# Attention scores' bias as stacked float16 high and low parts, stored by head group, with constants issued elsewhere

## Chip, cores and metric

The kernel runs on all 8 cores of one Trainium2 chip, with no exchange between cores: each pair of cores works on one batch of 1024 tokens, and each core of the pair produces half of its rows. The metric is the device time in microseconds of the slowest core. The kernel is written engine by engine: each of TensorE (PE), VectorE (DVE), ScalarE (ACT), GpSimd (POOL) and the DMA-issuing SyncE (SP) has its own list of instructions, and semaphores join them. Nothing reorders these lists at run time.

## What is computed

Two macaron layers on x of shape (4, 1024, 256). The change lies in the second layer's attention, with 16 heads of 16 features and relative position terms in queries and keys:

```python
q, k, v = (qkv[0] * scale, qkv[1], qkv[2])
attn = jnp.einsum('bhid,bhjd->bhij', q, k)
rp = _rp_bucket(N)            # clip(j - i, -31, 31) + 31
idx = rp[None, None]
qL = jnp.einsum('bhid,hdm->bhim', q, rpe_k_table)
attn = attn + jnp.take_along_axis(qL, idx, axis=-1)
kL = jnp.einsum('bhjd,hdm->bhjm', k * scale, rpe_q_table)
attn = attn + jnp.swapaxes(jnp.take_along_axis(kL, idx, axis=-1), 2, 3)
attn = jax.nn.softmax(attn, axis=-1)
out = jnp.einsum('bhij,bhjd->bhid', attn, v)
```

The two gathered terms are the bias in what follows. Outside a band of 63 keys around the diagonal they are constant per row and per column; within it they differ from element to element.

## The kernel before

The phases before are a feed-forward block, a local attention and the projections for this attention. Two parts matter here.

**Bias (class `Bias`, L1956).** `Bias.tensor` makes the band part of the bias with small products: eight groups `by_query`, which ScalarE copies out of PSUM (L2023), and then `by_key` blocks of 8 of the 96 key offsets, 12 blocks for each half m of the heads, whose high parts VectorE adds (L2053) and whose low parts ScalarE copies (L2031) and GpSimd adds (L2038). The result `Gt` is float32. `Bias.store(sp, m)` writes one half, 8 heads, to DRAM in four DMAs (L2015); `wait_out` waits for them.

**Attention (`rel_attend`, L2154).** The 16 heads are 4 groups n of 4 heads c. A tile t is 128 queries of one head against all 1024 keys: t = 16 n + 4 I + c, with I the block of queries, 64 tiles in all. There are 32 + 16 steps d; a step handles tiles 2d and 2d+1 and the later stages of older tiles:

- `by_query(t)` on PE: scores of the tile into PSUM `S` or `ST`. Four column groups of 32 queries run side by side, each on 54 rows of features in rows 0 to 53 or 64 to 117, in float16. The last products add the band: `identp` (a permutation, float32) times `Gx`, which SP has loaded from DRAM (`load_bias`, L2272 and L2275).
- `top(t)` on DVE: the row maximum (L2507). `band(t)` on ACT: the exponential of the band (L2449), into `Pb`. Up to tile 17 there are three score buffers, from then on two, so `by_query` of a tile waits for `band` three or two tiles back.
- `turn_band` on PE transposes `Pb` of step d-2 (L2593); ACT (L2455, the first eight) or DVE (L2497) copies it out.
- From step 10 on, `by_key(q)` on PE computes the same scores with keys in the rows, into the single buffer `ST`, for q = 2(d-10) and the one after it; `probabilities(q)` on ACT takes the exponential (L2431). The next `by_key` waits for it. `values` multiplies with V. Shifts for these scores come from the maxima of a whole group by way of SP DMAs (L2260).
- On POOL `store(g)` writes the bands of four tiles to DRAM (L2360), and `lower(u)` sums their lower parts (L2370, L2369) after every second store. `diagonals` on SP loads the stored bands back, sheared, and PE transposes them at steps 12, 14, 20, 22 and so on (L2737).

In a step the order on PE is `turn_band`, `by_key`, `by_query` twice, a turn if there is one, `by_key`, `values`; on ACT `probabilities`, `band`, `probabilities`, `band`. `fill` and `keep_clock` (L80) are products whose results nobody reads. The call order on SP at the start, which sets when each load is issued, is:

```python
load_queries(0)
load_keys(0)
load_queries(1)
load_keys(1, (0,))
bias.store(sp, 0)
load_values(0)
load_windows(0)
...
bias.wait_out(sp, 0)
load_bias(0)
load_keys(1, (1,))
load_bias(1)
bias.store(sp, 1)
```

ACT issues the constant rows of the three buffers of Q and K itself (`constants`, L2407 to L2412, 8 DMAs each): buffer 0 ahead of `bias.scalar`, buffers 1 and 2 behind it.

## Time and profile before

| | us |
|---|---|
| median of 3 runs | 487.34 (487.18 to 489.04) |
| the profiled execution, its own time | 487.53 |
| its span on the slowest core (core 5) | 485.8 |
| spans of the 8 cores | 472.7 to 485.8 |
| TensorE busy in the span | 407.0 (84%) |
| VectorE, ScalarE, GpSimd busy | 325.1, 237.8, 158.7 |

A time of the trace counts from the first instruction of the core's span. In the timeline each row is a start, a duration, the engine, the line, the operation, the tensors (written <- read) and the shapes; "xN" says that N equal instructions in a row were merged; the bracket gives the idle time of the engine before the row and what ended it. "SPq" and "ACTq" are DMA issues. This attention starts at about 270 us on core 5 and its last tile's values end at 461 us; what follows is the closing feed-forward block.

### The profile page before, as it was taken

The page shows a single profiled execution, that of the slowest core. Times are in us where ns is not written, and L with a number is a line of the kernel's source. Part 1 is how long each engine was busy: PE and PEld are TensorE (multiplying, and loading weights), DVE is VectorE, ACT ScalarE, POOL GpSimd, SP SyncE. Part 2 cuts the span into 40 slices and gives each one's busy share as a digit, 9 for nine tenths or more (in the row PEclk, how much of TensorE's full clock was granted, in tenths as well). Part 3 has the DMA queues.
Part 4 walks back from the last instruction along what each step waited for, and adds up shares of the span by engine and source line. Part 5 has one row for each costly group of instructions (what it writes and reads, how often), then busy time and mean ns, then how long its engine had stood idle before and what let it go on. Part 6 is the DMA issues. An engine that isn't in the chain of part 4 may idle for free. (4 is left out here: it accounts for less than half of the span.)

```text
span 485.8 us, 13819 instructions; the slowest of 8 cores (472.7 to 485.8 us)
## 1 busy us (share of the span) xinstructions
PE 407.0 (84%) x5743; PEld 257.2 (53%) x5743; DVE 325.1 (67%) x555; ACT 237.8 (49%) x368; POOL 158.7 (33%) x232
## 2 busy tenths in 40 slices
PE   1999698758889978986799699857699999999966
PEld 1766455333457745644466499524455455554452
DVE  3698874549666667888958548439858887871054
ACT  2798333200655357634231253115566787778722
POOL 3043381000000008911291548515642455334000
PEclk9999889869999999998999899979959999999998
DMA  6700059910300024000014334988571554502001
GB/s 193 242 2 2 0 69 130 130 22 1 87 5 4 1 51 141 0 1 1 1 51 144 105 99 111 168 163 210 150 196 54 145 166 108 137 35 78 3 0 44
DMA packets 50729, 39.49 MB, mean 81 GB/s; under 512 B 29830, under 2 KB 47084, under 8 KB 50604
## 3 DMA queue, kind: packets, MB, share of 16 engines
q1 hardware_dynamic: 48860, 31.91, 30.9%
q0 software_dynamic: 1280, 6.29, 3.3%
q8 instruction: 45, 0.74, 0.6%
q10 hardware_dynamic: 528, 0.42, 0.4%
q14 instruction: 16, 0.13, 0.1%
HBM read 20.37 MB, written 12.93 MB: 69 GB/s over the span
## 5 line engine op out<-in xcount | busy, mean ns | idle before, releaser
L2507 DVE TENSOR_REDUCE a1c_nm<-a1c_S 128x1 f32<-128x1024 f32 x58 | 68.7, 1219 | 20.8 <-PE a1c_S L2561 20.8
L2431 ACT ACTIVATE a1c_PT<-a1c_ST 128x1024 f32<-128x1024 f32 x51 | 52.2, 1023 | 7.8 <-PE a1c_ST L2561 7.8
L1650 POOL TENSOR_SCALAR a1p_edged<-a1p_edged 128x256 f32<-128x256 f32 x1 | 1.6, 1643 | 107.9 <-DMA a1p_blk<-in_blk_dram 107.9
L391 DVE TENSOR_TENSOR f_hlo<-f_h,f_hhi 128x512 f16<-128x512 f32 x32 | 28.5, 896 | 9.4 <-ACT f_hhi L247 9.2
L2449 ACT ACTIVATE a1c_Pb<-a1c_S,a1c_nm 128x192 f32<-128x192 f32 (+1 forms) x58 | 24.0, 415 | 20.3 <-DVE a1c_nm L2507 20.3
L2369 POOL TENSOR_TENSOR a1c_lt<-a1c_lt 128x256 f32<-128x256 f32 (+5 forms) x56 | 31.7, 566 | 4.4
L2561 PE MATMUL a1c_S<-a1c_KR,a1c_Q 54*32 54x512 f16 (+14 forms) x434 | 24.6, 348 | 7.4 <-DMA a1c_Gx<-a_bias 7.0
L241 ACT ACTIVATE f_h<-f_psH,b,a 128x512 f32<-128x512 f32 x32 | 24.8, 774 | 9.8 <-PE f_psH L427 9.7
L446 PE MATMUL f_psY<-sw2T,f_hhi 128*128 128x256 f16 x112 | 26.1, 274 | 3.2 <-DVE f_hlo L391 3.1
L2360 POOL DMA_DIRECT2D a_band<-a1c_Pb x16 | 9.1, 566 | 57.1 <-ACT a1c_Pb L2449 57.1
L427 PE MATMUL f_psH<-f_xhi,sw1T 128*128 128x512 f16 x64 | 25.3, 395 | 1.0 <-DVE f_xlo L296 1.0
L446 PE MATMUL f_psY<-sw2T,f_hlo 128*128 128x256 f16 x112 | 26.0, 272 | 0.0
L2561 PE MATMUL a1c_ST<-a1c_Q,a1c_KR 56*128 56x512 f16 (+5 forms) x140 | 20.8, 305 | 6.1 <-ACT a1c_PT L2431 5.3
L876 ACT ACTIVATE a_PT<-a_R 128x1024 f32<-128x1024 f32 x20 | 19.4, 1023 | 12.4 <-PE a_R L1241 12.1
L427 PE MATMUL f_psH<-f_xlo,sw1T 128*128 128x512 f16 x64 | 25.2, 394 | 0.0
L2053 DVE TENSOR_TENSOR a1b_G<-a1b_sums,a1b_G 64x512 f32<-64x512 f32 (+1 forms) x24 | 16.1, 687 | 13.2 <-ACT a1b_low L2031 12.9
L2061 PE MATMUL a1b_sums<-a_TK,a_KL 128*32 128x64 f16 x368 | 24.6, 200 | 0.2 <-issue 0.2
L2038 POOL TENSOR_TENSOR a1b_G<-a1b_G,a1b_low 64x512 f32<-64x512 f32 (+1 forms) x16 | 20.6, 1284 | 12.7 <-DVE a1b_G L2053 12.0
L2061 PEld LDWEIGHTS a1b_sums<-a_TK,a_KL 128*32 128x32 f16 x368 | 24.5, 161 | 0.4 <-issue 0.4
L2061 PE MATMUL a1b_sums<-a_TK,a_KH 128*32 128x128 f16 x368 | 24.7, 256 | 0.0
L2497 DVE COPY a1c_PbT<-a1c_T 96x512 f32<-96x512 f32 x24 | 16.5, 686 | 12.2 <-PE a1c_T L2593 12.1
L2061 PEld LDWEIGHTS a1b_sums<-a_TK,a_KH 128*32 128x32 f16 x368 | 24.5, 140 | 0.0
(400 smaller groups left out, 1099.7 us busy)
## 6 DMA issues: line engine op xcount, KB each, us to landing
a_band<-a1c_Pb POOLq DMA_DIRECT2D x16, 384.0 KB, 3.2
a_bias<-a1b_G SPq DMA_DIRECT2D x8, 384.0 KB, 5.8
a1c_Dt<-a_band SPq DMA_DIRECT2D x16, 126.0 KB, 2.8
a1c_Q<-a_qk SPq DMA_DIRECT2D x24, 64.0 KB
a1c_KL<-a_qk SPq DMA_DIRECT2D x24, 64.0 KB
a1c_KR<-a_qk SPq DMA_DIRECT2D x24, 64.0 KB
a1c_Gx<-a_bias SPq DMA_DIRECT2D x16, 96.0 KB, 3.9
a1c_Gx<-a_bias SPq DMA_DIRECT2D x16, 80.0 KB, 3.4
```

The source lines that it names most:

```text
L241: nc.scalar.activation(h[:, n % NB, :], psH[:, n % NB, :], ACT.Gelu, bias=G.b1[:, m:m + 1], scale=G.a1[:, m:m + 1]).then_inc(s["h"], 1)
L391: nc.vector.tensor_tensor(hlo[:, n % NB, :], h[:, n % NB, :], hhi[:, n % NB, :], ALU.subtract).then_inc(s["hlo"], 1)
L427: last = nc.tensor.matmul(psH[:, n % NB, :], G.sw1T[:, k, m * P:m * P + P], x[:, i % 2, k, :], start=(k + part == 0), stop=(k == KD - 1 an ...
L446: last = nc.tensor.matmul(psY[:, i % 2, t, :], x[:, n % NB, t * P:t * P + P], G.sw2T[:, m, :], start=(m + part + t % 2 == 0), stop=(m == M ...
L876: nc.scalar.activation(PT[:, n % 2, 2 * a:2 * a + 2, :], R[:, 2 * a:2 * a + 2, :], ACT.Exp, scale=0.25).then_inc(s["sexp"], 1)
L2038: self.nc.gpsimd.tensor_tensor(self.place_of(u), self.place_of(u), self.low_of(u), ALU.add).then_inc(self.s["low_added"], 1)
L2061: return self.nc.tensor.matmul(out, w, x, start=start, stop=stop, skip_group_check=True)
L2369: add = lambda o, x, y: nc.gpsimd.tensor_tensor(o, x, y, ALU.add)
L2431: nc.scalar.activation(PT[:, q % 8, :, :], place(q), ACT.Exp).then_inc(s["exp"], 1)
L2449: nc.scalar.activation(Pb[:, band_slot(t), w0:GW], own_scores(t)[:, I * P - 32 + w0:I * P - 32 + GW], ACT.Exp, bias=nm[:, n % 2, col:col + ...
L2507: nc.vector.tensor_reduce(nm[:, n % 2, col:col + 1], own_scores(t), AX.X, ALU.max, negate=True).then_inc(s["max"], 1)
L2561: return nc.tensor.matmul(out, w, x, start=start, stop=stop, skip_group_check=True)
```

## The change

The bias goes to TensorE as two float16 parts instead of one float32. A new tile `Gf` takes the loaded float32 rows of a group in one half of the partitions (rows 0 to 63 for even groups, 64 to 127 for odd); ScalarE copies it to float16 in the same rows of `Gx` (`high_bias`), and the difference to that, float16 too, goes to the other 64 rows, computed by VectorE for group 0 and by GpSimd for the others (`low_bias`). One product per block over 128 rows with a float16 `identp` adds both. The stores go out by group of 4 heads, the loads and waits are by head, the constants of buffer 0 are issued by SP, and `LEAD`, the number of warming products ahead of tile 0, goes from 14 to 0.

```diff
@@ Bias
-    def store(self, sp, m):
+    def store(self, sp, n):
+        m, e = divmod(n, 2)
         self.wait_sums(sp, m + 1)
...
-                             self.Gt[at + odd:at + 32:2, :, :, :].rearrange("p h r x -> p h (r x)")
-                             ).then_inc(self.s[f"out{m}"], 16)
+                             self.Gt[at + odd:at + 32:2, 4 * e:4 * e + 4, :, :].rearrange("p h r x -> p h (r x)")
+                             ).then_inc(self.s[f"out{n}"], 16)
-LEAD = 14
+LEAD = 0
...
-        Gx = sb("Gx", [P, 2, 4, 8, BW])
-        identp = sb("identp", [P, P])
+        Gf = sb("Gf", [P, 4, 8, BW])
+        Gx = sb("Gx", [P, 2, 4, 8, BW], F16)
+        identp = sb("identp", [P, 64], F16)
@@ SP
             def load_bias(n):
+                bias.wait_out(sp, n)
                 if n >= 2:
-                    bias.wait_out(sp, 1)
-                    sp.wait_ge(s["S"], PER * (n - 1))
+                    sp.wait_ge(s["lo_first" if n == 2 else "lo"], 4)
...
             load_queries(0)
             load_keys(0)
-            load_queries(1)
-            load_keys(1, (0,))
-            bias.store(sp, 0)
+            constants(sp, 0)
             load_values(0)
             load_windows(0)
...
+            bias.store(sp, 0)
+            load_queries(1)
             sp.wait_ge(s["zero"], 1)
-            bias.wait_out(sp, 0)
             load_bias(0)
-            load_keys(1, (1,))
+            bias.store(sp, 1)
+            load_keys(1)
             load_bias(1)
-            bias.store(sp, 1)
+            bias.store(sp, 2)
+            bias.store(sp, 3)
             load_queries(2)
-            load_keys(2, (0,))
@@ POOL
+            def low_bias(n):
+                own, other = halves(n)
+                pool.wait_ge(s["low"], 2 * n - 1)
+                pool.wait_ge(s["vl"], max(n - 1, 1))
+                for c in range(4):
+                    pool.wait_ge(s["hi"], 4 * n + c + 1)
+                    nc.gpsimd.tensor_tensor(Gx[other, n % 2, c, :, :], Gf[own, c, :, :], Gx[own, n % 2, c, :, :], ALU.subtract
+                                            ).then_inc(s["lo"], 1)
+                    pool.wait_ge(s["lo"], 4 * (n - 1) + c + 1)
             for g in range(NGRP * NQT):
                 store(g)
+                if g % NQT == 2 and g // NQT + 1 < NGRP:
+                    low_bias(g // NQT + 1)
                 if g % 2 == 1:
                     lower(g // 2)
@@ ACT
-            constants(0)
             bias.scalar(act)
-            constants(1)
-            constants(2)
+            constants(act, 1)
+            constants(act, 2)
+
+            def high_bias(n, c):
+                own, other = halves(n)
+                if n >= 2 and c == 0:
+                    act.wait_ge(s["S"], PER * (n - 1))
+                act.wait_ge(s[f"g_in{n % 2}{c}"], 32 * (n // 2 + 1))
+                nc.scalar.activation(Gx[own, n % 2, c, :, :], Gf[own, c, :, :], ACT.Copy).then_inc(s["hi"], 1)
+
+            for c in range(4):
+                high_bias(0, c)
...
                 if q == 0:
-                    bias.wait_out(act, 0)
-                    bias.wait_out(act, 1)
+                    for n in range(NGRP):
+                        bias.wait_out(act, n)
...
             for d in range(LAST):
+                if d % 8 >= 6 and d // 8 + 1 < NGRP:
+                    for c in (2 * (d % 2), 2 * (d % 2) + 1):
+                        high_bias(d // 8 + 1, c)
@@ DVE
             bias.vector(dve)
+            own, other = halves(0)
+            for c in range(4):
+                dve.wait_ge(s["hi"], c + 1)
+                nc.vector.tensor_tensor(Gx[other, 0, c, :, :], Gf[own, c, :, :], Gx[own, 0, c, :, :], ALU.subtract
+                                        ).then_inc(s["lo_first"], 1)
@@ PE
-                    pe.wait_ge(s[f"g_in{n % 2}"], NG_ * (n // 2 + 1))
+                if I == 0 and n == 0:
+                    pe.wait_ge(s["lo_first"], c + 1)
+                if I == 0 and n > 0:
+                    pe.wait_ge(s["lo"], 4 * (n - 1) + c + 1)
...
-                            at, x = 64 * g, 64 * g + 32 * (w % 2)
-                            ins = mm(own_scores(t)[32 * w:32 * w + 32, lo:hi], identp[at:at + 64, x:x + 32],
-                                     Gx[at:at + 64, n % 2, c, a // 2, lo - first:hi - first], False, True)
+                            ins = mm(own_scores(t)[32 * w:32 * w + 32, lo:hi], identp[:, 32 * (w % 2):32 * (w % 2) + 32],
+                                     Gx[:, n % 2, c, a // 2, lo - first:hi - first], False, True)
```

Where the instructions go, at the three places that the prediction speaks of. On ACT, between the bias phase and the first exponentials of bands (L2231 issues constants of K, L2441 is `high_bias`, L2475 the exponential of `band`, L2484 the copy of transposed bands), the list of the changed kernel from its last constant to step 7 is:

```order
L2231 DMA a1c_KR<-a_consts 7x4x512
L2441 ACTIVATE a1c_Gx<-a1c_Gf 64x768 x4
L2475 ACT_TABLE_LOAD
...
L2475 ACTIVATE a1c_Pb<-a1c_ST,a1c_nm 128x192
L2441 ACTIVATE a1c_Gx<-a1c_Gf 64x768 x2
L2484 ACTIVATE a1c_PbT<-a1c_T 96x512
L2475 ACTIVATE a1c_Pb<-a1c_S,a1c_nm 128x192 x2
L2441 ACTIVATE a1c_Gx<-a1c_Gf 64x768 x2
L2484 ACTIVATE a1c_PbT<-a1c_T 96x512
```

The four copies of group 0 stand behind the eight plus eight constant DMAs of buffers 1 and 2, and group 1's pairs stand ahead of the copies of transposed bands at steps 6 and 7. At steps 14 and 15, in the same kernel, group 2's pairs stand ahead of a `probabilities` (L2457; L2497 copies a transposed diagonal):

```order
L2441 ACTIVATE a1c_Gx<-a1c_Gf 64x768 x2
L2457 ACTIVATE a1c_PT<-a1c_ST 128x1024
L2497 ACTIVATE a1c_DT<-a1c_T 128x512
L2475 ACTIVATE a1c_Pb<-a1c_S,a1c_nm 128x192
L2457 ACTIVATE a1c_PT<-a1c_ST 128x1024
L2475 ACTIVATE a1c_Pb<-a1c_S,a1c_nm 128x192
L2441 ACTIVATE a1c_Gx<-a1c_Gf 64x768 x2
L2457 ACTIVATE a1c_PT<-a1c_ST 128x1024
```

Nothing stood there before; the rest of the list is as it was. On POOL, the end of the first `lower` (L2384) and what follows it, where before two stores stood next to each other:

```order
L2384 TENSOR_TENSOR a1c_Dt<-a1c_lt 128x8
L2375 DMA a_band<-a1c_Pb 128x768
L2417 TENSOR_TENSOR a1c_Gx<-a1c_Gf,a1c_Gx 64x768 x4
L2375 DMA a_band<-a1c_Pb 128x768
L2385 AFFINE_SELECT a1c_lt<-a1c_Pb 128x1280
```

The four subtractions of group 1 (L2417) stand behind store 2 and ahead of store 3 and the second `lower`.

## Rows read from the trace of the kernel before

**Rows 1.** Spans of the cores, with the mean granted TensorE clock.

```profile
core 1: 483.1 us, clock 0.953
core 5: 485.8 us, clock 0.946
```

**Rows 2.** Timeline of core 5, start of the bias phase, ACT and PE.

```profile
270.65 0.47 ACTq L2407 DMA_DIRECT2D a1c_Q<-a_consts  x1
...
274.85 1.51 ACT L2023 ACTIVATE a1b_G<-a1b_sums 128x768 f32<-128x768 f32 x2 [6.31 <-issue]
...
275.72 0.87 PE L2061 MATMUL a1b_sums<-a_TQH,a_QH 128*32 128x384 f16 x8 [2.80 <-ACT a1b_G L2023]
...
282.40 0.81 ACT L2023 ACTIVATE a1b_G<-a1b_sums 128x768 f32<-128x768 f32 x1 [0.19 <-PE a1b_sums L2061]
...
283.51 0.81 ACT L2023 ACTIVATE a1b_G<-a1b_sums 128x768 f32<-128x768 f32 x1 [0.30 <-PE a1b_sums L2061]
```

**Rows 3.** Timeline of core 5, from the first store to the fourth maximum.

```profile
298.06 4.66 SPq L2015 DMA_DIRECT2D a_bias<-a1b_G  x4
...
308.08 2.93 SPq L2272 DMA_DIRECT2D a1c_Gx<-a_bias  x4
...
316.21 0.43 ACTq L2412 DMA_DIRECT2D a1c_KR<-a_consts  x1
...
321.21 0.63 PE L2561 MATMUL a1c_S<-a1c_KR,a1c_Q 54*32 54x448 f16 x8 [7.00 <-DMA a1c_Gx<-a_bias]
...
322.20 2.36 DVE L2507 TENSOR_REDUCE a1c_nm<-a1c_S 128x1 f32<-128x1024 f32 x2 [11.89 <-PE a1c_S L2561]
...
327.61 2.35 DVE L2507 TENSOR_REDUCE a1c_nm<-a1c_S 128x1 f32<-128x1024 f32 x2
```

**Rows 4.** Timeline of core 5: stores 1 and 2 on POOL, tile 19 and `by_key(0)` on PE.

```profile
334.18 0.55 POOL L2360 DMA_DIRECT2D a_band<-a1c_Pb  x1 [3.85 <-ACT a1c_Pb L2449]
...
340.88 0.56 POOL L2360 DMA_DIRECT2D a_band<-a1c_Pb  x1
...
346.18 0.41 PE L2561 MATMUL a1c_S<-a1c_KR,a1c_Q 54*32 54x448 f16 x8 [0.35 <-ACT a1c_Pb L2449]
...
349.01 0.34 PE L2561 MATMUL a1c_ST<-a1c_Q,a1c_KR 57*128 57x128 f16 x2 [0.64 <-DMA a1c_Q<-a1c_mhl]
```

**Rows 5.** Groups by line and form: busy us, mean ns of one, idle us before.

```profile
L247 ACT ACTIVATE f_hhi<-f_h 128x512 f16<-128x512 f32 x32 | 20.2, 630 | 1.0
...
L1476 DVE TENSOR_TENSOR b_xlo<-b_xT,b_xhi 128x512 f16<-128x512 f32 x3 | 2.1, 690 | 0.8 <-ACT b_xhi L1437 0.7
...
L618 POOL TENSOR_TENSOR a_all_l<-a_weights,a_all_h 128x448 f16<-128x448 f32 x4 | 5.3, 1330 | 0.3
...
L2038 POOL TENSOR_TENSOR a1b_G<-a1b_G,a1b_low 64x512 f32<-64x512 f32 x14 | 17.9, 1281 | 3.2 <-DVE a1b_G L2053 2.6
```

**Rows 6.** Timeline of core 5: exponentials 8 and 10, and `by_key(9)`.

```profile
367.05 1.02 ACT L2431 ACTIVATE a1c_PT<-a1c_ST 128x1024 f32<-128x1024 f32 x1 [0.19 <-PE a1c_ST L2561]
...
368.43 0.39 PE L2561 MATMUL a1c_ST<-a1c_Q,a1c_KR 56*128 56x128 f16 x3
...
371.10 1.02 ACT L2431 ACTIVATE a1c_PT<-a1c_ST 128x1024 f32<-128x1024 f32 x1 [0.43 <-PE a1c_ST L2561]
```

**Rows 7.** Timeline of PE on core 5: a change from 128-row to 64-row products, and a tile's bias.

```profile
368.98 0.61 PE L2561 MATMUL a1c_PV<-a1c_PT,a1c_VL 128*17 128x256 f32 x8
369.52 0.63 PE L2561 MATMUL a1c_PV<-a1c_DT,a_BDv 64*16 64x128 f32 x16
...
421.04 0.26 PE L2561 MATMUL a1c_S<-a1c_Gx,a1c_identp 64*32 64x96 f32 x4
...
421.13 0.25 PE L2561 MATMUL a1c_S<-a1c_Gx,a1c_identp 64*32 64x96 f32 x4
```

**Rows 8.** Windows of core 5: busy us (instructions) by engine, granted clock, DMA share, GB/s.

```profile
340.00:350.00 10.00, 7.24 (x183) 4.34 (x168) 8.48 (x11) 4.75 (x11) 7.17 (x14) 1.00 0.41 128
350.00:360.00 10.00, 8.12 (x135) 4.86 (x125) 8.09 (x8) 6.35 (x10) 3.75 (x5) 0.68 0.93 230
```

62 lines of the change are left out of this document (31 added, 31 removed).

## Prediction

> **What bounds the kernel now.** I read the spans of the cores first. They end at different times because they start their phases at different times; core 5 ends last, core 1 is 2.7 us ahead of it [rows 1], so the sum is made on core 5 and checked on core 1. Its span is 485.8 us, 1.7 us less than the profiled execution's 487.53 us, which itself lies 0.2 us above the median of the runs shown.
>
> Then the timeline of the stretch that the change touches, in four places.
>
> (a) The bias phase starts with eight DMA issues on ScalarE, and behind them wait the copies that TensorE needs back: ScalarE's first copy starts at 274.85, TensorE stands still for 2.80 us and comes back with products of 0.87 us a group [rows 2].
>
> (b) The attention's first tile waits for the bias rows. The sums of the first half are stored from 298.06, loaded back from 308.08, and TensorE starts tile 0 at 321.21 after 7.00 us of waiting for them; VectorE had waited 11.89 us [rows 3]. ScalarE's last constant DMA is issued at 316.21 [rows 3], which costs nothing now.
>
> (c) Up to step 10 VectorE's row maxima, 1.2 us each, set the pace. GpSimd works behind: its store at 334.18 opens the first `lower`, its store at 340.88 comes when that is done [rows 4]. The first score product by key, at step 10, starts at 349.01 [rows 4].
>
> (d) From step 10 to 31 TensorE is nearly always busy and the exponentials of ScalarE are close behind: exponential 8 starts at 367.05 and ends 0.36 us before the product at 368.43 that must wait for it; exponential 10 starts at 371.10 after 0.43 us of idle time [rows 6]. Between 350 and 360 us the granted clock of this core averaged 0.68, so for over half of that stretch it was at the lower of its two levels, 1.2 instead of 2.4 GHz; in the ten microseconds before, TensorE had been busy for 7.24 of 10 [rows 8]. That costs this core some 3 us, and I leave it where it is.
>
> **The change, part by part.**
>
> *Constants off ScalarE's head.* Without the eight issues the first copy can start when TensorE's first group is done, some 1 us after the phase starts at 270.65, at 271.7 instead of 274.85. The following copies then go at the pitch of 1.1 us that the last two show [rows 2]: the eighth at 271.7 + 7 x 1.1 = 279.4 instead of 283.51. All of the bias phase comes 4.1 us sooner. The eight issues on SP stand ahead of a store that waits for sums anyway.
>
> *The way to tile 0.* The store is now a quarter of the whole (half as many bytes as before), ten query DMAs are put between it and the loads of the bias, and the loads carry eight DMAs instead of ten. With the sums 4.1 us sooner the rows should be in by about 307 to 311. But ScalarE issues the constants of the two other buffers before its first `high_bias`: they end at 316.21 + 0.43 - 4.1 = 312.5. This queue, which was nobody's bound, becomes the gate. Then come the copy of 64x768 elements (0.63 us for 512 [rows 5], so 0.85) and four subtractions on VectorE at 0.69 x 768/512 = 1.0 us [rows 5] before its first maximum: 312.5 + 0.85 + 4.0 = 317.4 instead of 322.20 [rows 3]. The next tiles' products are ready by then, so three maxima follow without a gap, and the fourth starts at about 321.2 (0.3 us of it for the first exponential, for which the function table is loaded there) instead of 327.61 [rows 3]: the lead phase runs **6.4 us** sooner. The 14 warming products that go away stood ahead of the 7.00 us of waiting [rows 3] and cost nothing; without that cover they would be 14 x 512 columns at 2.4 GHz, 3 us. The memset of half the size lies ahead of GpSimd's first sums and costs nothing either.
>
> *GpSimd's subtractions of group 1.* They are behind store 2, which is behind the first `lower`: 340.88 - 6.4 + 0.56 = 335.0 [rows 4]. A subtraction with float16 result is nearest to the row of 448 elements at 1330 ns, 2.97 ns an element, so 2.3 us for 768; the lower bound is the float32 row, 1281 ns for 512, so 1.9 us [rows 5]. Four of them end at 344.2, and the fourth is waited for by TensorE before tile 19, which started at 346.18 [rows 4]. It can start at 344.3, only 1.9 us sooner. From there to the first product by key it was 2.8 us, 0.64 of them waiting for a DMA [rows 4] that is now early: 2.2, so 346.5 instead of 349.01. **Gain left at step 10: 2.5 us.** Two pairs of ScalarE's copies stand at steps 6 and 7 too, ahead of the copies that TensorE's transposes wait for; they cost 2.4 us of the 6.4 at tile 16. This is hidden by GpSimd's wait; were GpSimd faster, the gain would stop at 4.0 us. What queues behind the subtractions on GpSimd, store 3 and the second `lower`, ends near 351, and is wanted at step 12, about 355. Behind store 3 stands SP with the diagonal loads; about 2 us are left there.
>
> *ScalarE's copies of groups 2 and 3.* At steps 14, 15, 22 and 23 a pair of copies, 1.65 us, goes ahead of an exponential. At step 14 the 0.19 us of idle time before that exponential and the 0.36 us after it are used up [rows 6]: 1.65 - 0.19 - 0.36 = 1.1 us for TensorE. At step 15 it is 1.65 less 0.43 of idle time [rows 6] less 0.1: 1.1. Twice 2.2 is **+4.4 us**. Bounds: nothing, if every wait of ScalarE later in the step gives it back, and 6.6, all four in full. I take the value that the rows give, since TensorE has no idle time left in which to catch up. GpSimd's other eight subtractions, 9.2 us a group, end more than a step before their tiles.
>
> *The products themselves.* A float32 product is two instructions, and four run side by side: the second round starts 0.09 us after the first [rows 7]. One float16 round of the same columns should take 0.04. That is 0.14 us less a tile, 0.28 a step. But these products now use all 128 rows between products on 64 rows. Where such a change stands now, eight products of 256 float32 columns, two rounds of 0.213 us, take from 368.98 to 369.52 until the next form starts [rows 7]: 0.54 instead of 0.43, so 0.11 for the change of form. A step gets three more of them, 0.33 us. Net +0.05 a step, and half of the steps have an exponential to wait for: **+0.3 us** in all. Bounds: -2.2 (changes free, gain only in the eight steps with a transpose between the two products by key) and +4.4 (0.16 a change, nothing hidden in 22 steps).
> The Trainium skill, page "TensorEngine Tiling (Array Packing)", section "Key Properties", speaks against the change: a change of tiling mode, unlike a change of tile, drains TensorE. By that rule the gain of one float16 pass is taken back, as in the sum; if changes were free the sum would be 2.5 us lower. The 0.11 us above agrees that such a change costs something.
>
> *The waits for all four stores* before the first exponential: SP issues the last of them near 327, and 346 is when it counts. Nothing.
>
> **Sum:** -2.5 + 4.4 + 0.3 = +2.2 us, on core 5 and about +4 on core 1, which stays behind it. 487.53 + 2.2 = 489.7 for such an execution, 0.2 less for the median: **489.5 us**. About 0.5%, or 2.4 us, is what a measurement can tell from no change; this is just within it.
>
> **Rivals.**
> *Faster: the early start comes through.* GpSimd takes 1.9 us, so the gain at step 10 is 4.0; ScalarE's waits for the maxima absorb half of the copies, +2.2; changes of form are nearly free, -2.0. -3.8: 483.5 us. For it: ScalarE is idle for over a quarter of the stretch [rows 8]. Against it: that idle time stands behind the delayed exponential.
> *Slower: the change of form sets the tile.* TensorE must empty before and after every bias round. Forecast and rival part where a change costs more than 0.12 us; at 0.16 with nothing hidden it is +4.1 over the forecast's 0.3, but the steps with pairs of copies hide some of it: take +3.2, 492.7 us. For it: TensorE has hardly any idle time. Against it: the row shows 0.11. The same page's rule of a drain is this mechanism, with all of its cost open.
> *The start does not come forward as said.* The rows of group 0 land later than 312.5, behind ten query DMAs on a full set of queues; with 3 us of the 6.4 left, GpSimd ends 3.4 later: +5.6, 492.9 us. For it: the loads now take 13 us from 308.08 to 321.21. Against it: half the bytes are stored.
>
> **How the numbers follow.** Forecast 0.45 (its own range 487.5 to 491.5; 0.30 of the 0.45 same, as its centre is within the bound of 489.8, and 0.15 slower). Faster rival 0.28 (0.26 faster, 0.02 same). Slower rival 0.17, all slower. Late start 0.10 (0.04 same, 0.06 slower). Together faster 0.26, same 0.36, slower 0.38. The range reaches from 482.5, under the faster rival, to 493.0.
>
> **What would show it.** Right: ScalarE's first copy near 271.7; the last constant issue, not a landing, ahead of the first `high_bias`; first maximum near 317; tile 19 waiting for GpSimd; one float16 round a tile with gaps of 0.1 us on both sides; TensorE waiting for exponentials of over 1 us at steps 14, 15, 22 and 23. Wrong: no wait for GpSimd at tiles 17 to 19 (the gain passes on), or no such waits at steps 14 and 15, or a step that is longer or shorter by over 0.2 us where no copies stand. A stretch at the lower clock that goes from this core, or comes to one more, would shift the time by some 3 us without any of this.

## The result, and the profile after

The changed kernel takes 489.56 us (median of 19 runs, 487.28 to 504.04), the kernel before 486.51 (19 runs on the same chips). The ratio is 1.0063, with a 95% interval of 1.0038 to 1.0087: slower by 0.6%, or 3.0 us. The forecast was 489.5. In some executions of any of these kernels one die runs at a lower clock and the time is some per cent longer (504.04 is one): the ratios and intervals here and below leave these out, and so does the time given for x8.

The profiled execution took 489.2 us, its span is 487.4 on core 1. Spans and clocks, as in [rows 1]:

```profile
core 1: 487.4 us, clock 0.938
core 5: 480.7 us, clock 0.954
```

Now core 1 ends last and core 5 does not, so nothing can be compared by the time of the trace itself. All lengths below count from the first product of the bias phase (272.12 on core 1), and marks are the starts of row maxima on VectorE: "tile 0" is the first maximum, "tile 19" the twentieth. The expectations of the experiments number them from one (maximum 10 is tile 9, maximum 20 is tile 19). The table holds medians over the eight cores of the profiled execution, worked out from these starts; the end is that of VectorE's last instruction, 2.6 us ahead of the end of the span. "x" kernels are the experiments below.

| us | start to tile 0 | 0 to 9 | 9 to 19 | 19 to 28 | 28 to 63 | 63 to end | whole |
|---|---|---|---|---|---|---|---|
| before | 51.0 | 11.7 | 12.7 | 18.5 | 67.0 | 48.8 | 209.7 |
| changed | 46.9 | 10.8 | 16.0 | 19.0 | 70.8 | 49.6 | 213.3 |
| x1 | 37.0 | 15.0 | 12.6 | 26.8 | 67.0 | 49.5 | 208.4 |
| x2 | 46.5 | 10.8 | 15.7 | 18.9 | 67.7 | 49.2 | 209.5 |
| x3 | 51.4 | 12.2 | 13.0 | 19.0 | 71.3 | 48.9 | 216.4 |
| x4 | 42.5 | 11.7 | 16.0 | 27.0 | 70.8 | 49.2 | 216.6 |
| x5 | 37.0 | 14.5 | 12.6 | 23.6 | 67.0 | 48.6 | 203.3 |
| x6 | 42.5 | 11.9 | 16.0 | 22.9 | 72.4 | 48.9 | 213.9 |
| x7 | 46.6 | 10.8 | 16.0 | 21.2 | 68.8 | 49.3 | 212.5 |
| x8 | 46.3 | 11.2 | 14.9 | 19.9 | 71.4 | 50.2 | 215.7 |
| x9 | 36.9 | 15.2 | 12.6 | 22.7 | 67.0 | 49.8 | 204.2 |
| x10 | 42.5 | 12.2 | 15.9 | 20.4 | 68.8 | 49.2 | 209.2 |
| x11 | 46.6 | 10.8 | 12.4 | 19.1 | 72.4 | 49.2 | 210.1 |

The first two rows hold the result: 5 us gained up to tile 9, 3.3 given back by tile 19, 4.3 more by tile 63.

**The start.** Core 1 of the changed kernel, ScalarE and TensorE; it answers to [rows 2]:

```profile
272.12 0.56 PE L2062 MATMUL a1b_sums<-a_TQH,a_QH 128*32 128x384 f16 x8 [1.05 <-PEq L1719]
...
273.42 0.81 ACT L2024 ACTIVATE a1b_G<-a1b_sums 128x768 f32<-128x768 f32 x1 [3.44 <-PE a1b_sums L2062]
...
280.84 0.81 ACT L2024 ACTIVATE a1b_G<-a1b_sums 128x768 f32<-128x768 f32 x1 [0.16 <-PE a1b_sums L2062]
```

The first copy now waits for TensorE and starts 1.3 us after its first product (4.2 in [rows 2]); the eighth is 8.7 us behind it, where it was 12.8.

**The way to tile 0.** The same core, SP, ScalarE and VectorE, as in [rows 3]:

```profile
295.38 2.94 SPq L2016 DMA_DIRECT2D a_bias<-a1b_G  x4
...
303.45 4.87 SPq L2290 DMA_DIRECT2D a1c_Gf<-a_bias  x8
...
314.25 0.43 ACTq L2231 DMA_DIRECT2D a1c_KR<-a_consts  x1
314.73 3.04 ACT L2441 ACTIVATE a1c_Gx<-a1c_Gf 64x768 f16<-64x768 f32 x4 [9.22 <-issue]
...
315.60 3.56 DVE L2520 TENSOR_TENSOR a1c_Gx<-a1c_Gf,a1c_Gx 64x768 f16<-64x768 f32 x4 [7.96 <-ACT a1c_Gx L2441]
319.19 2.35 DVE L2541 TENSOR_REDUCE a1c_nm<-a1c_S 128x1 f32<-128x1024 f32 x2
...
322.95 2.48 DVE L2541 TENSOR_REDUCE a1c_nm<-a1c_S 128x1 f32<-128x1024 f32 x2
```

The releaser of the first copy is "issue": ScalarE waited for no data, it worked through its own 16 constant DMAs for 9.22 us. The copies take 0.8 us each and the subtractions 0.9.

**Steps 6 to 10.** The same core, all engines, as in [rows 4]:

```profile
333.41 2.36 DVE L2541 TENSOR_REDUCE a1c_nm<-a1c_S 128x1 f32<-128x1024 f32 x2
...
333.90 1.57 ACT L2441 ACTIVATE a1c_Gx<-a1c_Gf 64x768 f16<-64x768 f32 x2
...
336.23 1.06 PE L2627 MATMUL a1c_T<-ident,a1c_Pb 128*96 128x128 f32 x4 [2.06 <-ACT a1c_PbT L2484]
...
336.87 1.57 ACT L2441 ACTIVATE a1c_Gx<-a1c_Gf 64x768 f16<-64x768 f32 x2
336.90 6.78 POOL L2417 TENSOR_TENSOR a1c_Gx<-a1c_Gf,a1c_Gx 64x768 f16<-64x768 f32 x4
...
338.11 1.23 DVE L2541 TENSOR_REDUCE a1c_nm<-a1c_ST 128x1 f32<-128x1024 f32 x1 [2.34 <-PE a1c_ST L2595]
...
344.50 0.41 PE L2595 MATMUL a1c_S<-a1c_KR,a1c_Q 54*32 54x448 f16 x8 [0.45 <-ACT a1c_Pb L2475]
...
347.15 0.34 PE L2595 MATMUL a1c_ST<-a1c_Q,a1c_KR 57*128 57x128 f16 x2 [0.46 <-DMA a1c_Q<-a1c_mhl]
```

Read it as a chain: a pair of copies stands ahead of ScalarE's copy of the transposed bands (L2484), TensorE's transposes wait 2.06 us for that, the scores come behind them, and VectorE, which had no gap here before, waits 2.34 us. GpSimd's four subtractions end at 343.68. Tile 19's first product, which may not start before the fourth of them, starts at 344.50 and had waited for a band exponential. It is so on all eight cores: the fourth subtraction ends 0.8 to 1.1 us ahead of tile 19's first product, and the other three 0.7 to 2.0 us ahead of those of tiles 16 to 18. GpSimd holds up nobody here.

**Steps 14 and 15.** ScalarE and TensorE of the same core at step 14, as in [rows 6]:

```profile
363.64 1.57 ACT L2441 ACTIVATE a1c_Gx<-a1c_Gf 64x768 f16<-64x768 f32 x2
365.11 1.01 ACT L2457 ACTIVATE a1c_PT<-a1c_ST 128x1024 f32<-128x1024 f32 x1
...
366.18 0.39 PE L2595 MATMUL a1c_ST<-a1c_Q,a1c_KR 56*128 56x128 f16 x3 [0.43 <-ACT a1c_PT L2457]
```

TensorE waits for the exponential behind the pair, 0.43 us here and 0.74 us at step 15. The maxima of steps 15, 16, 23 and 24 come 4.65, 4.45, 5.08 and 4.88 us after those of the step ahead; before it was 4.05, 3.81, 4.05 and 3.81.

**The bias products.** TensorE in step 20, core 1 of the changed kernel:

```profile
388.28 0.36 PE L2595 MATMUL a1c_S<-a1c_KL,a1c_Q 54*32 54x320 f16 x4
...
388.62 0.23 PE L2595 MATMUL a1c_S<-a1c_Gx,a1c_identp 128*32 128x96 f16 x4
388.78 0.36 PE L2595 MATMUL a1c_S<-a1c_KL,a1c_Q 54*32 54x320 f16 x4
...
389.12 0.23 PE L2595 MATMUL a1c_S<-a1c_Gx,a1c_identp 128*32 128x96 f16 x4
389.27 0.66 PE L2773 MATMUL a1c_T<-ident,a1c_Dt 128*128 128x128 f32 x4
```

and the same step on core 1 of the kernel before:

```profile
387.21 0.36 PE L2561 MATMUL a1c_S<-a1c_KL,a1c_Q 54*32 54x320 f16 x4
...
387.44 0.26 PE L2561 MATMUL a1c_S<-a1c_Gx,a1c_identp 64*32 64x96 f32 x4
...
387.61 0.35 PE L2561 MATMUL a1c_S<-a1c_KL,a1c_Q 54*32 54x320 f16 x4
...
388.09 0.66 PE L2737 MATMUL a1c_T<-ident,a1c_Dt 128*128 128x128 f32 x4
```

From the first score product of the two tiles to the transposes behind them it is 0.99 us now and was 0.88.

**The clock.** Windows of core 1, changed kernel:

```profile
330.00:340.00 10.00, 7.54 (x115) 3.76 (x114) 7.66 (x8) 7.65 (x14) 9.20 (x13) 0.77 0.78 210
340.00:350.00 10.00, 8.05 (x127) 3.54 (x125) 8.14 (x10) 4.62 (x10) 9.01 (x11) 0.89 0.34 85
350.00:360.00 10.00, 8.60 (x104) 3.83 (x105) 6.35 (x7) 6.83 (x11) 5.87 (x10) 0.66 0.91 224
```

The granted clock stood at the lower level for parts of all three stretches. By the clock records between 320 and 400 us, a core of the changed kernel had 10 to 27 us at 1.2 GHz there, one of the kernel before 3 to 10, but for its core 5, on which the prediction was made, with 16.5. The long stretch of core 5 is gone in the changed kernel, and cores 1, 3, 4 and 7 have one: steps 11 to 13 together take 14.0 us on core 5 of the kernel before and 11.1 on core 5 now, 11.0 on core 1 of the kernel before and 12.8 now.

### The profile page after: what moved, and what is told of

The parts are those of the page before. It is cut to its first block and busy times, and to the rows that moved or that the text cites. A ratio compares the mean times of both kernels' runs of the same rounds, so it can differ in the third digit from the quotient of the medians.

```text
span 487.4 us, 13319 instructions; the slowest of 8 cores (476.8 to 487.4 us)
## 1 busy us (share of the span) xinstructions
PE 408.9 (84%) x5457; PEld 247.3 (51%) x5457; DVE 328.3 (67%) x559; ACT 250.3 (51%) x384; POOL 175.8 (36%) x244
## 5 line engine op out<-in xcount | busy, mean ns | idle before, releaser
L2541 DVE TENSOR_REDUCE a1c_nm<-a1c_S 128x1 f32<-128x1024 f32 x58 | 68.8, 1219 | 8.1 <-PE a1c_S L2595 6.9
L2457 ACT ACTIVATE a1c_PT<-a1c_ST 128x1024 f32<-128x1024 f32 x51 | 52.2, 1023 | 7.6 <-PE a1c_ST L2595 7.5
L391 DVE TENSOR_TENSOR f_hlo<-f_h,f_hhi 128x512 f16<-128x512 f32 x32 | 29.8, 937 | 7.8 <-ACT f_hhi L247 7.3
L2384 POOL TENSOR_TENSOR a1c_lt<-a1c_lt 128x256 f32<-128x256 f32 (+5 forms) x56 | 31.7, 566 | 4.4
L2475 ACT ACTIVATE a1c_Pb<-a1c_S,a1c_nm 128x192 f32<-128x192 f32 (+1 forms) x58 | 23.9, 415 | 18.0 <-DVE a1c_nm L2541 17.8
L2595 PE MATMUL a1c_S<-a1c_KR,a1c_Q 54*32 54x512 f16 (+12 forms) x434 | 24.7, 349 | 9.2 <-DVE a1c_Gx L2520 8.2
L2531 DVE COPY a1c_PbT<-a1c_T 96x512 f32<-96x512 f32 x24 | 16.5, 686 | 16.4 <-PE a1c_T L2627 16.2
L2627 PE MATMUL a1c_T<-ident,a1c_Pb 128*96 128x128 f32 x128 | 21.6, 294 | 4.1 <-ACT a1c_PbT L2484 3.5
L2039 POOL TENSOR_TENSOR a1b_G<-a1b_G,a1b_low 64x512 f32<-64x512 f32 (+1 forms) x16 | 20.6, 1287 | 11.1 <-DVE a1b_G L2054 10.4
```

The costliest lines, as they stand in the source:

```text
L391: nc.vector.tensor_tensor(hlo[:, n % NB, :], h[:, n % NB, :], hhi[:, n % NB, :], ALU.subtract).then_inc(s["hlo"], 1)
L2039: self.nc.gpsimd.tensor_tensor(self.place_of(u), self.place_of(u), self.low_of(u), ALU.add).then_inc(self.s["low_added"], 1)
L2384: add = lambda o, x, y: nc.gpsimd.tensor_tensor(o, x, y, ALU.add)
L2457: nc.scalar.activation(PT[:, q % 8, :, :], place(q), ACT.Exp).then_inc(s["exp"], 1)
L2475: nc.scalar.activation(Pb[:, band_slot(t), w0:GW], own_scores(t)[:, I * P - 32 + w0:I * P - 32 + GW], ACT.Exp, bias=nm[:, n % 2, col:col + ...
L2541: nc.vector.tensor_reduce(nm[:, n % 2, col:col + 1], own_scores(t), AX.X, ALU.max, negate=True).then_inc(s["max"], 1)
```

## Experiments

Each is the kernel before or the changed kernel with one edit. "Before" in a result is the kernel before on the same chip at the same time.

### x1: the start alone, bias left float32

```diff
-        Gf = sb("Gf", [P, 4, 8, BW])
-        Gx = sb("Gx", [P, 2, 4, 8, BW], F16)
+        Gx = sb("Gx", [P, 2, 4, 8, BW])
...
-                if I == 0 and n == 0:
-                    pe.wait_ge(s["lo_first"], c + 1)
-                if I == 0 and n > 0:
-                    pe.wait_ge(s["lo"], 4 * (n - 1) + c + 1)
+                if I == 0:
+                    pe.wait_ge(s[f"g_in{n % 2}{c}"], 32 * (n // 2 + 1))
+                if I == 3:
+                    pe.wait_ge(s[f"g_in{n % 2}4"], 32 * (n // 2 + 1))
```

(`high_bias`, `low_bias` and the first subtractions are gone, `identp` and the products are those of before, and SP loads block 7 a second time into the upper rows.)

> The start of the change alone: constants of buffer 0 on SP, stores by head group, loads and waits by head, no warming products; the band's bias stays float32 on 64 rows, no copies and no subtractions. Kernel before: phase start to first maximum 51.0 us (median of the cores), maximum of tile 20 to that of tile 63 85.4 us; changed kernel 46.9 and 88.9 to 90.2. Theory (the late parts and products took back what the start gave): the last bias loads are issued some 38 us after the phase start and land 4 us later, so the first maximum is at 43 after the phase start, 8 us sooner than before; the steps 10 to 31 take 85.4 again; the whole run 480 (479 to 483), ratio to before 0.985. Rival (the loads share full queues, so the transfers bound the start): first maximum at 47, whole run 483.5. Rival (the lower clock in the lead phase comes from the emptied start): maximum 10 to maximum 20 takes over 14 us instead of 12.7, and stretches at 1.2 GHz appear between 325 and 345.

Measured: 483.46 us, ratio 0.9918 (0.9885 to 0.9951). Steps 14 to 31 take 67.0 again. But the start came out far better than any theory had it, and the run worse than the first theory's 480 (479 to 483): tile 0 stands at 37.0, 14 us sooner than before, 3.3 us of it are lost up to tile 9 and 8 between tiles 19 and 28. Core 7 of x1, all engines:

```profile
307.76 2.35 DVE L2509 TENSOR_REDUCE a1c_nm<-a1c_S 128x1 f32<-128x1024 f32 x2 [1.66 <-PE a1c_S L2563]
...
311.43 0.43 ACTq L2230 DMA_DIRECT2D a1c_KR<-a_consts  x1
...
311.95 1.28 ACT L2452 ACT_TABLE_LOAD   x1 [7.99 <-DVE a1c_nm L2509]
...
313.79 0.63 PE L2563 MATMUL a1c_S<-a1c_KR,a1c_Q 54*32 54x448 f16 x8 [3.14 <-ACT a1c_Pb L2452]
...
325.48 7.65 SPq L2016 DMA_DIRECT2D a_bias<-a1b_G  x8
...
339.44 2.48 SPq L2272 DMA_DIRECT2D a1c_Q<-a1c_mhl  x4
...
343.19 0.50 PE L2563 MATMUL a1c_ST<-a1c_Q,a1c_KR 57*128 57x128 f16 x2 [5.73 <-DMA a1c_Q<-a1c_mhl]
```

The first maximum was done near 309, but ScalarE begins the first exponential with its table load at 311.95, behind the last of its 16 constant DMAs, and TensorE waits 3.14 us for it: the queue that is the gate of tile 0 in the changed kernel is one here too, some tiles later. No run takes it away in the float32 form.

Further on TensorE waits 5.73 us for the shift rows, which SP issues only at 339.44, behind eight stores and ten query loads. Steps 11 and 12 then run at 4.20 us and not 3.62, with the clock at 1.2 GHz. So SP's list, with slack before, is the next gate. The third theory's sign, a slower lead phase, did not show (12.6 us from tile 9 to 19), though each core has a stretch at 1.2 GHz of 14 to 17 us that starts between 330 and 341 us.

### x2: no float16 parts of groups 2 and 3

```diff
-                if d % 8 >= 6 and d // 8 + 1 < NGRP:
+                if d % 8 >= 6 and d // 8 + 1 < 2:
...
-                if g % NQT == 2 and g // NQT + 1 < NGRP:
+                if g % NQT == 2 and g // NQT + 1 < 2:
...
-                if I == 0 and n > 0:
+                if I == 0 and n == 1:
```

> The changed kernel without the float16 copies and subtractions of groups 2 and 3 (their tiles use the parts of groups 0 and 1, so that part of the bias is left out of the result). Theory (ScalarE's copies cost the steady phase what they hold up): the maxima around steps 15, 16 and 23, 24 go from 4.65, 4.45, 5.08, 4.88 back to 4.05, 3.81, 4.1, 3.85; that is 3.3 us of span, and 1.6 more on the cores that showed a stretch at 1.2 GHz near 395; whole run 486 (485 to 487). The lead phase (maximum 10 to 20, 15.3 to 16.0 us) is as in the changed kernel. Rival (the idle time of ScalarE absorbs the copies, and the products are what makes the steps longer): the steps stay at 4.4 or more and the run at 489.

Measured: 486.3 us, ratio 0.9983 (0.9957 to 1.0009), so 3.3 under the changed kernel. Steps 15, 16, 23 and 24: 4.15, 3.82, 4.14 and 3.82 us. The four pairs cost 0.50 + 0.63 + 0.94 + 1.06 = 3.1 us of every core's path. On three cores of the changed kernel step 24 took 6.45 us, with a stretch at 1.2 GHz in it; in x2 no core had that. What is left in tiles 28 to 63 over the kernel before, 67.7 against 67.0, is the price of the products.

### x3: the change of form alone

```diff
-                            at, x = 64 * g, 64 * g + 32 * (w % 2)
-                            ins = mm(own_scores(t)[32 * w:32 * w + 32, lo:hi], identp[at:at + 64, x:x + 32],
-                                     Gx[at:at + 64, n % 2, c, a // 2, lo - first:hi - first], False, True)
+                            x = 64 * g + 32 * (w % 2)
+                            ins = mm(own_scores(t)[32 * w:32 * w + 32, lo:hi], identp[:, x:x + 32],
+                                     Gx[:, n % 2, c, a // 2, lo - first:hi - first], False, True)
```

> The kernel before with one thing changed: the float32 bias products run over all 128 rows (the added rows meet zero weights) and not over 64, so the number of products, their columns and all else are the same, and only the change of form between 64-row and 128-row products is added, four more a step. Theory of my sum (0.11 us a change, half of it behind exponentials): steps without other work, 17 to 20 and 25 to 28, now 3.78 on average, go to about 4.0, maximum 20 to maximum 63 from 85.4 to 89, whole run 490.5 (489 to 492). Rival (a change of form is free): 85.4 and 487. Rival (full drain, 0.16 and more, nothing hidden): steps at 4.3 or more, 497.

Measured: 492.65 us, ratio 1.0127 (1.0077 to 1.0176), 5.9 over the kernel before and just over the 492 of the theory; four runs. Step 20 on core 4 of x3:

```profile
388.62 0.36 PE L2561 MATMUL a1c_S<-a1c_KL,a1c_Q 54*32 54x320 f16 x4
...
388.96 0.37 PE L2561 MATMUL a1c_S<-a1c_Gx,a1c_identp 128*32 128x96 f32 x8
389.26 0.36 PE L2561 MATMUL a1c_S<-a1c_KL,a1c_Q 54*32 54x320 f16 x4
...
389.90 0.66 PE L2737 MATMUL a1c_T<-ident,a1c_Dt 128*128 128x128 f32 x4
```

1.28 us where the kernel before has 0.88, and nothing else was changed. By the starts of the rows 0.11 of the 0.40 us lie between the first tile's scores and its bias products (0.34 against 0.23), 0.13 between these and the second tile's scores (0.30 against 0.17), and 0.16 between those and the transposes (0.64 against 0.48), where the first way is gone once more. So three changes of form are new, as in the sum, and not four as in the expectation: at the end 64-row products gave way to transposes over 128 rows before too. A change costs 0.11 us where nothing else is in the figure, and 0.13 in the mean of the three. With one float16 round in place of two float32 instructions the changed kernel has 0.99, so that gives 0.29 back. Both sizes are close to those of the sum (0.11 and 0.28). Where TensorE is the bound, a step is 0.40 longer in x3 (step 21: 4.18 against 3.78) and 0.11 in the changed kernel (3.89); behind exponentials it is 0.1 (step 20: 3.93 against 3.84) and nothing.
The Trainium skill, page "TensorEngine Tiling (Array Packing)", section "Key Properties", says that a change of tiling mode drains TensorE, and this run agrees that each one costs time: 0.11 to 0.13 us.

### x4: the first gate opened

```diff
             bias.scalar(act)
-            constants(act, 1)
-            constants(act, 2)
@@ SP
             load_keys(1)
+            constants(sp, 1)
             load_bias(1)
             bias.store(sp, 2)
             bias.store(sp, 3)
             load_queries(2)
+            constants(sp, 2)
```

> The changed kernel with the constants of buffers 1 and 2 issued by SP (behind the keys of group 1 and the queries of group 2) and not by ScalarE ahead of the first copies. Theory (this queue is the gate of tile 0): the first copy starts when its rows land, about 36 us after the phase start instead of 42.6, the last subtraction ends near 41.5 and the first maximum is at 42 instead of 47; maximum 10 to 20 stays 15.3 to 16.0, the steps after too, so the run is 5 us shorter than the changed kernel: 484.5 (483.5 to 487). Rival (something behind takes it back: GpSimd's subtractions, the loads of group 1, which are now 4 us later in SP's list, or the lower clock): first maximum at 42, but maximum 20 gains under 2.5 us and the run is 487.5 to 489.

Measured: 493.33 us, ratio 1.0119 (1.0072 to 1.0166). Core 7 of x4, ScalarE, VectorE, SP and TensorE:

```profile
305.17 0.84 ACT L2441 ACTIVATE a1c_Gx<-a1c_Gf 64x768 f16<-64x768 f32 x1 [1.89 <-DMA a1c_Gf<-a_bias]
...
312.42 2.36 DVE L2541 TENSOR_REDUCE a1c_nm<-a1c_S 128x1 f32<-128x1024 f32 x2
...
344.83 2.49 SPq L2278 DMA_DIRECT2D a1c_Q<-a1c_mhl  x4
...
348.88 0.50 PE L2595 MATMUL a1c_ST<-a1c_Q,a1c_KR 57*128 57x128 f16 x2 [5.31 <-DMA a1c_Q<-a1c_mhl]
```

The gate was one: the first copy now waits for its data, and tile 0 is at 42.5, 4.4 us sooner. The gain is still there at tile 19 (69.9 after the start of the phase, 73.6 in the changed kernel) and then more than lost: step 10 takes 10.6 us against 4.4, and tiles 19 to 28 27.0 against 19.0. The eight stores and ten query loads in front of the shifts on SP now had eight constants behind them, and eight more stood ahead of the loads of group 1. So the theory had the first maximum right and the run wrong, and the rival had the kind of cause right, but not its place (maximum 20 kept 3.7 us, where it allowed 2.5) nor its size (489 at most).

### x5: x1 with the shifts ahead of the queries of group 2

```diff
             bias.store(sp, 3)
-            load_queries(2)
             for n in range(NGRP):
                 shift_rows(n)
+                if n == 0:
+                    load_queries(2)
                 diagonals(n)
```

> The kernel of x1 (the start of the change with float32 bias) with the query loads of group 2 moved on SP from ahead of the four shift DMAs of group 0 to behind them. x1 on core 7: maximum of tile 0 at 37.2 us after the phase start, tile 20 at 65.5, then TensorE idle for 5.73 us before the first product by key until the shifts landed, issued at 339.44 behind ten query DMAs, while their values were ready near 333.5. Theory (SP's list is the next gate, and everything behind step 10 hangs on it): the shifts are issued 6 us sooner, the idle time goes, step 10 falls from 10 us to 5 or less and the run from 483.5 to 477.5 (476.5 to 479). Rival (the stores of the second half, whose sums end late, hold SP as well, and behind step 10 the first diagonals wait for GpSimd): 480 to 482. Rival on the clock (the stretch of 17 us at 1.2 GHz from 341 was caused by those 5.7 us of idle time): without the idle time it is shorter and steps 11 and 12 are 3.6 us instead of 4.2; otherwise they stay 4.2.

Measured: 479.87 us, ratio 0.9851 (0.9816 to 0.9886): 3.6 under x1 by the place of ten DMAs on one queue, and the best of all. Core 7 of x5, SP and TensorE:

```profile
328.60 8.31 SPq L2016 DMA_DIRECT2D a_bias<-a1b_G  x8
336.95 3.15 SPq L2272 DMA_DIRECT2D a1c_Q<-a1c_mhl  x4
...
341.41 0.34 PE L2564 MATMUL a1c_ST<-a1c_Q,a1c_KR 57*128 57x128 f16 x2 [1.82 <-DMA a1c_Q<-a1c_mhl]
```

Step 10 falls from 10.1 to 6.8 us. It does not reach 5, and the run not the theory's 479, for the first rival's reason: the eight stores stand ahead as well. Steps 11 to 13 stay at 4.20, 4.20 and 6.0. The stretch at 1.2 GHz that covers them is 13.7 us long, where it was 17.1 on seven of the cores of x1: the wait may have set its length, but the stretch does not go away with it.

### x6: x4 with the same move

```diff
             bias.store(sp, 3)
-            load_queries(2)
-            constants(sp, 2)
             for n in range(NGRP):
                 shift_rows(n)
+                if n == 0:
+                    load_queries(2)
+                    constants(sp, 2)
                 diagonals(n)
```

> The kernel of x4 (float16 parts, constants of buffers 1 and 2 on SP) with the queries and constants of group 2 moved behind the shift DMAs of group 0. x4 opened the first gate (first maximum 42.5 after the phase start, 4.4 sooner than in the changed kernel), but its shifts were issued at 344.8 and step 10 took 7.9 to 12.2 us against 4.0 to 4.8. Theory (SP's list took the gain back): shifts 9 us sooner, step 10 back at about 4.5, run 485 (484 to 487), 4.5 under the changed kernel's 489.56. Rival (the copies and subtractions of group 1 hold the lead phase anyway): 488 to 490.

Measured: 491.05 us, ratio 1.0065 (1.0033 to 1.0096). A miss: step 10 did come back, to 4.6 us, but my edit put the diagonals of group 0 behind 18 DMAs. Core 1 of x6:

```profile
348.68 2.03 SPq L2320 DMA_DIRECT2D a1c_Dt<-a_band  x4
...
355.50 1.09 PE L2774 MATMUL a1c_T<-ident,a1c_Dt 128*128 128x128 f32 x4 [4.16 <-DMA a1c_Dt<-a_band]
```

The third gate on one list: 4.16 us of waiting, and 6.4 to 9.5 us for step 13.

### x7: one copy a step

```diff
-                if d % 8 >= 6 and d // 8 + 1 < NGRP:
-                    for c in (2 * (d % 2), 2 * (d % 2) + 1):
-                        high_bias(d // 8 + 1, c)
...
                 band(2 * d + 1)
+                if d % 8 >= 4 and d // 8 + 1 < NGRP:
+                    high_bias(d // 8 + 1, d % 4)
```

> The changed kernel with one float16 copy at the end of each of steps 4 to 7, 12 to 15 and 20 to 23 on ScalarE, behind the step's second band exponential, and not two at the head of steps 6, 7 and so on. Changed kernel: maxima around steps 7 and 8 4.0 to 4.7 and 3.0 to 3.7 against 2.3 before, steps 15, 16, 23, 24 longer by 0.6, 0.6, 1.0, 1.0. Theory (a pair of copies costs what exceeds the idle time of ScalarE in one step, so one of 0.8 us a step, behind what others wait for, is nearly absorbed): all these steps return to within 0.2 us, 3.3 us of span in steps 10 to 31 go, and of the 3 us in the lead phase 2 or more; run 485.5 (484.5 to 487). Rival (what counts is the sum of ScalarE's work, wherever it stands): the same time spread over more steps, run 489.

Measured: 488.92 us, ratio 1.003 (0.9998 to 1.0062). Half right. In tiles 28 to 63 the copies now cost 68.75 - 67.68 (x2) = 1.1 us and not 3.1. In the lead phase nothing was gained: tiles 9 to 19 take 16.0 as in the changed kernel, step 6 now 3.34 and steps 7 and 8 2.97 and 3.34. My reading is that there ScalarE is in the loop from one transpose to the next, and a copy is paid wherever it stands; no run isolates it. Most cores also had longer stretches at 1.2 GHz near 345 (19 to 28: 21.2 against 19.0), which took up what was left; why is open.

### x8: warming products

```diff
-LEAD = 0
+LEAD = 14
...
-                    fill(6 if d == 0 else 1)
+                    fill(6 if d == 0 else 3)
```

> The changed kernel with the 14 warming products ahead of tile 0 back and three instead of one in each of the steps 1 to 9. It asks what the lower clock costs: in the changed kernel each core has one to three stretches at 1.2 GHz between 300 and 353 us, 13 to 30 us in all, against 3.4 to 10 us before. Theory (TensorE's emptier start brings these stretches, and they hold the lead phase): no stretch at 1.2 GHz between 320 and 353, steps 12 and 13 at 3.6 and 3.9 on all cores, maximum 10 to 20 shorter by 0.7 or more, run 488 or less. Rival (in the lead phase VectorE and ScalarE set the pace, whatever the clock): the stretches go, and the times of the lead phase and the run stay within 0.5 us; if the fills hold up transposes, 1 to 2 us more.

Measured: 488.9 us (four runs), ratio 1.0022 (0.9968 to 1.0075): no gain, nor a loss that can be told. On the four cores without a stretch at 1.2 GHz between 320 and 345, tiles 9 to 19 took 14.6 us, against 15.3 to 16.2 on the others: the lower clock costs 0.7 to 1.7 us of the lead phase. But on all cores the stretch near 345 stayed. The theory falls in its main part.

### x9: x5 with more idle products ahead of step 10

```diff
                 if d == JLAG:
-                    fill(4)
+                    fill(16)
```

> The kernel of x5 with 16 instead of 4 idle products of 512 columns ahead of the first product by key, where TensorE waits 1.8 to 3.2 us for the shifts. In x5 every core has a stretch of 13.7 us at 1.2 GHz from about 335 to 350, and steps 11 to 13 take 4.2, 4.2 and 4.7 to 6.5 us against 3.6, 3.6 and 3.8 on most cores of the kernel before. Theory (the stretch follows from the idle time before step 10): it ends 7 us or more sooner, steps 11 to 13 come back by 2 us or more, run 477.5 (476.5 to 479). Rival (the thin load of the whole lead phase brings it, not this gap): the stretch stays, steps 11 to 13 stay within 0.5 us, run 480, or up to 2 us more where the products hold up the first product by key.

Measured: 480.15 us, ratio 0.9868 (0.9821 to 0.9915), the same as x5. The cores part. A window of core 0 in x9:

```profile
340.00:350.00 10.00, 9.53 (x223) 5.63 (x223) 7.68 (x9) 6.98 (x12) 3.17 (x8) 1.00 0.65 167
```

and of the same core in x5:

```profile
340.00:350.00 10.00, 9.58 (x118) 5.44 (x118) 5.59 (x6) 6.03 (x10) 4.98 (x6) 0.50 0.79 191
```

On cores 0 and 2 the stretch is gone and steps 11 to 13 take 3.62, 3.62 and 3.8 to 4.0; on most others they take up to 4.20, 4.20 and 5.6 to 6.2. A full stretch costs the three steps 13.9 to 14.5 us against 11.0 to 11.2, so 2.8 to 3.4 us. On core 5 it is down to 3.4 us and steps 11 and 12 take 3.62, but step 13 takes 6.16, where TensorE also waits 1.15 us for the sheared bands from SP. The metric is the last core, and it kept its stretch.

### x10: the float16 form, mended

```diff
-            constants(act, 1)
-            constants(act, 2)
@@ SP
             load_keys(1)
+            constants(sp, 1)
...
-            load_queries(2)
...
                 if n == 0:
+                    load_queries(2)
+                    constants(sp, 2)
                     load_keys(2)
```

(with the copies as in x7)

> The float16 parts with each cost that was found taken away as far as that goes: constants of buffers 1 and 2 on SP (x4), queries and constants of group 2 on SP behind the shifts, the diagonals and the loads of bias of group 2 (in x6 they stood ahead of the diagonals, and step 13 took 6.4 to 9.5 us, TensorE idle for 4.16 waiting for them), and one copy a step (x7). Theory (gates in a row on SP's list, and the pairs of copies): first maximum 42.5 after the phase start, step 10 under 5, step 13 under 6, steps 14 to 24 as in x7, run 484.5 (483.5 to 486.5), 5 under the changed kernel and 4 to 5 over x5, since the conversion ahead of tile 0 (5.5 us of first maximum) and the copies in the lead phase are left. Rival (another gate behind): 487 to 490.

Measured: 485.08 us, ratio 0.9971 (0.9941 to 1.0002), 4.5 under the changed kernel and 5.2 over x5. Each part came as said: 42.5 for tile 0, 4.7 for step 10, 5.5 for step 13, 68.8 for tiles 28 to 63. So 4.5 us of the changed kernel's time were order of issue and the place of the copies. What x5 still has over x10 is 5.5 us at tile 0, 3.3 in tiles 9 to 19 and 1.8 in tiles 28 to 63, the places of the conversions and changes of form; x10 makes up for part of it: 2.3 us up to tile 9, where its ScalarE has no constants to issue ahead of the first exponentials, and 3.2 in tiles 19 to 28.

### x11: no float16 parts of group 1

```diff
-                if d % 8 >= 6 and d // 8 + 1 < NGRP:
+                if d % 8 >= 6 and 2 <= d // 8 + 1 < NGRP:
...
-                if g % NQT == 2 and g // NQT + 1 < NGRP:
+                if g % NQT == 2 and 2 <= g // NQT + 1 < NGRP:
```

(the counts in the waits follow, and GpSimd clears the half of `Gx` at the start)

> The changed kernel without the copies and subtractions of group 1 (its tiles add zero, so its part of the band's bias is left out of the result; GpSimd clears that buffer once at the start). Theory (ScalarE's pairs of copies at steps 6 and 7, not GpSimd, hold the lead phase): maxima around steps 7 and 8 at 2.3 instead of 4.0 to 4.7 and 3.0 to 3.7, maximum 10 to 20 12.7 instead of 15.3 to 16.0, run 486.5 (485.5 to 488). Rival (SP's list gates step 10 also in the changed kernel): the lead phase gains 3 us and step 10 gives 1.5 or more of it back, run 488 to 489.

Measured: 486.66 us, ratio 0.9996 (0.9963 to 1.003), 2.9 under the changed kernel. Steps 7 and 8 take 2.27 and 2.32 us again, and tiles 9 to 19 12.4 and not 16.0. The run takes away copies and subtractions together; what tells them apart is the trace of the changed kernel above, in which TensorE waits 2.06 us for ScalarE behind the first pair and every subtraction ends 0.7 us or more ahead of the products that need it. The run gained less than the lead phase, since in tiles 28 to 63 x11 takes 72.4 us, as x6 does, and not 70.8: step 24 takes 6.45 us, with a stretch at 1.2 GHz, on five cores and not on three.

## Why the prediction came out as it did

**The total was right, in part by its terms and in part by luck.** By the medians of the eight cores: the lead phase ends 2.0 us sooner (75.6 to 73.6 at tile 19), and the first product by key stands 1.6 us sooner (77.8 to 76.2; forecast 2.5), tiles 19 to 63 take 4.3 more (forecast 4.4 + 0.3), and the rest of the kernel 0.8 more, which was not in the sum and ranges over 1.6 us between kernels that have the same code there.

*Constants off ScalarE's head: right.* The eighth copy stands 4.1 us sooner, as forecast.

*The gate: right.* ScalarE's own constants released the first copy. Tile 3 stands 50.8 us after the start on core 1 and stood 56.9 after it on core 5 of [rows 3]: 6.1 us sooner, forecast 6.4. Core 5 had been late before; by the medians of the cores, 56.1 and 50.7, it is 5.4. x4 shows the gate by opening it.

*GpSimd's subtractions: wrong, and this is the step that failed.* I took 2.3 us each from the row with float16 result, with 1.9 as the lower bound [rows 5]. Four took 6.78 us, 1.70 each, under the bound. The four therefore ended 0.8 to 1.1 us ahead of tile 19's products and nobody waited for them, which the forecast had named as a sign of being wrong. At 2.3 us each they would have ended 2.4 us later and been waited for.
The Trainium skill, page "GPSIMD Engine Reference", section "Performance versus the Vector engine", has about 2.6 cycles of 1.2 GHz an element for an operation with two inputs. By that it would be an estimated 1.66 us for 768 elements, and the trace agrees: 1.64 in the mean of all twelve. A float16 result did not make it slower: 2.1 ns an element against 2.5 of the float32 row, also on 64 partitions [rows 5]. The row of 2.97 ns an element was 128 partitions high, these are 64; whether that is the cause no run here shows.

*The copies at steps 6 and 7: mis-sized.* I had them at 2.4 us, hidden by GpSimd's wait. They are the bound, and with the subtractions gone too tiles 9 to 19 are 3.6 us shorter (x11), and the run 2.9. The forecast's "the gain would stop at 4.0" is what happened, at 2.0. A wrong wait and a copy cost that was too small stood in for each other, so the total hid both.

*The copies at steps 14 to 23: right in mechanism, over-sized.* Forecast 4.4, measured 3.1 (x2): 1.1 for the first two pairs and 2.0 for the second two. 1.1 a pair was too much in steps 14 and 15 (0.50 and 0.63); that ScalarE gives some back later in the step is my reading and no run isolates it. On three cores a stretch at 1.2 GHz adds 1.6.

*The products: right in mechanism, under-sized in the net.* Three changes a step at 0.11 us and 0.28 for the round that goes were forecast, 0.11 to 0.13 and 0.29 measured (x3). A step on which TensorE is the bound is 0.11 us longer instead of 0.05, and tiles 28 to 63 without the late copies take 0.7 us more than before (x2), where 0.3 was forecast for all.

*The rivals.* The faster one needed changes of form at next to nothing, and x3 excludes that; its other half, a faster GpSimd, came true and brought nothing. The slower one needed over 0.12 a change. The late start did not occur: in x4 the first copy starts with its rows 35 us after the phase start, and in the changed kernel only at 42.6, behind the constants.

*The clock* was left where it was in the sum, and did not stay there: the stretch that cost core 5 some 3 us is gone there, as the last sentence of the forecast allowed, and the core that ends last now has another. That the two nearly cancel in the slowest core is luck. It cost core 1 of the changed kernel 1.7 us in steps 12 and 13 (4.07 and 5.10 against 3.59 and 3.89 on core 5). Its cause stays open: warming products moved the stretches (x8) or removed them on two cores (x9), and a shorter wait ahead of step 10 left them in place, 3.4 us shorter on seven cores (x5).
